# Squares of a Hadamard stage computed by ScalarE instead of VectorE, with the step order of all engines laid out anew

## The edit

The square of the ReLU's result, a product of the tile with itself on VectorE, becomes a second activation of ScalarE that works in place and signals a new semaphore. VectorE waits for that semaphore and begins with sum and difference; it drains its own pipeline before them only from the third pair on. The step lists of all five engines are replaced: the step of the square leaves VectorE's stream and joins ScalarE's, and the steps of all stages are interleaved in a new order. Of the lists, the last lines of TensorE and ScalarE are shown here.

```diff
 TURNS = {
     "PE": (
...
-        "b2 c1 b4 c2 b4 c2 b6 c2 b6 c1 b1 c1 b4 c1 b1 c1 b3 c8"
+        "a2 b1 c1 b1 c1 a1 b3 a2 c1 a1 c1 a6 c3 b6 c2 b4 c1 b2 c1 b3 c1 b2 c2 b1 c2 b6 c1 b3 c1 b4 c12"
...
     "ACT": (
...
-        "b1 c8 s11 r12"
+        "c12 s11 r12"
...
+        b_squared = sem("b_squared")
...
+            def square_pair(b, p):
+                act.wait_ge(b_relu, HC * b + p + 1)
+                act.activation(sqB[:, p % 2, :, :].rearrange("p h c -> p (h c)"),
+                               sqB[:, p % 2, :, :].rearrange("p h c -> p (h c)"), ACT.Square).then_inc(b_squared, 1)
...
                     relu_pair(b, 0)
                     yield
+                    square_pair(b, 0)
+                    yield
                     for p in range(1, HC):
                         relu_pair(b, p)
+                        yield
+                        square_pair(b, p)
                         yield
                         square_high(b, p - 1)
                         yield
...
-            def square(b, p):
-                dve.wait_ge(b_relu, HC * b + p + 1)
-                dve.tensor_tensor(sqB[:, p % 2, :, :], sqB[:, p % 2, :, :], sqB[:, p % 2, :, :], ALU.mult)
-
             def sum_and_difference(b, p):
-                dve.drain()
+                dve.wait_ge(b_squared, HC * b + p + 1)
+                if p >= 2:
+                    dve.drain()
...
                     for p in range(HC):
-                        square(b, p)
-                        yield
                         sum_and_difference(b, p)
                         yield
```

More of the change, by code:

```diff
@@ L41 @@
     "PE": (
[5 rows of a table removed]
[5 rows of a table added]
     ),
     "ACT": (
[6 rows of a table removed]
[6 rows of a table added]
     ),
     "DVE": (
[7 rows of a table removed]
[7 rows of a table added]
     ),
     "POOL": (
-        "a3 b1 a3 c1 b1 a1 r1 a1 r1 a1 c1 b1 a2 r2 a1 c1 b1 r2 c1 r2"
+        "a3 b1 a3 c1 b1 a2 r2 a1 c1 b1 a2 r2 a1 c1 b1 r2 c1 r2"
     ),
     "SP": (
-        "a2 c2 a2 c1 a1 r1 a1 c1 r1 s16 r1 s12 r2"
+        "a1 c1 a1 c1 a2 c1 a2 r1 c1 r1 s16 r1 s12 r2"
     ),
```

## The computation

```python
def hbitlinear(x, w, bits):
    xh = fwht(x)                  # Hadamard transform of the last dimension
    xq = act_quant(xh, bits)      # 8 bits, one scale for each row
    wq = weight_quant(w)          # ternary
    return jnp.einsum('bsh,oh->bso', xq, wq)

def _L0_ffn_ref(hidden_states, w_up, w_down):   # w_up 1024 x 512, w_down 512 x 1024
    h = hbitlinear(hidden_states, w_up, ACT_BITS)
    h = jnp.square(jax.nn.relu(h))
    out = hbitlinear(h, w_down, ACT_BITS)
    return out

x = x + jnp.tanh(g_xattn[0]) * _L0_xattn_ref(_layernorm(x), fside, ctx)    # quantised SwiGLU
x = x + jnp.tanh(g_ffn[0]) * _L0_ffn_ref(_layernorm(x), L0_ffn_w_up, L0_ffn_w_down)
x = x + jnp.tanh(g_xattn[1]) * _L1_xattn_ref(_layernorm(x), ctx, Wq, bq, Wk, bk)   # attention
x = x + jnp.tanh(g_ffn[1]) * _L1_ffn_ref(_layernorm(x), ...)               # 32 experts, top 4
```

## Baseline

| | |
|---|---|
| median of two runs | 1264.33 us |
| profiled execution: its own time | 1266.05 us |
| profiled execution: span of the trace | 1264.2 us |
| busy share of the span: TensorE, VectorE, ScalarE | 89%, 63%, 47% |
| mean granted clock of TensorE | 0.943 |

### Profiler output for the unedited kernel

One profiled execution on the slowest core, in us unless ns is written; L12 is line 12 of the kernel. 1 busy time (PEld: TensorE's weight loads), 2 busy tenths in 40 slices (PEclk: granted clock), 3 DMA queues, 4 the chain that ended last, 5 costly groups with the idle time before them and its releaser, 6 DMA issues.

```text
span 1264.2 us, 16350 instructions
## 1 busy us (share of the span) xinstructions
PE 1119.3 (89%) x6436; PEld 668.2 (53%) x6436; DVE 802.2 (63%) x1411; ACT 589.1 (47%) x887; POOL 164.0 (13%) x163
## 2 busy tenths in 40 slices
PE   3548989789889767999999997999999999999993
PEld 2325455455454233444444444777777787785441
DVE  4577888987988954332441223777767766763765
ACT  3745674874777654430220213555555555552210
POOL 0000010001000000000057600000000000000775
PEclk8669899889899897999999998999999999999997
DMA  8150140035005126750035533999999999994776
GB/s 326 50 182 17 34 150 17 34 118 202 14 1 170 47 62 162 245 230 1 1 134 208 194 100 117 290 312 300 276 328 313 288 270 285 271 245 149 215 229 214
DMA packets 181388, 215.03 MB, mean 170 GB/s; under 512 B 90816, under 2 KB 126272, under 8 KB 180800
## 3 DMA queue, kind: packets, MB, share of 16 engines
q1 hardware_dynamic: 171072, 180.43, 47.7%
q0 software_dynamic: 10240, 33.56, 8.1%
HBM read 125.62 MB, written 67.37 MB: 153 GB/s over the span
## 4 chain that ended last, share of the span: by engine, by line
PE 50%; DMA 4%; DVE 2%; POOL 2%; issue 1%; ACT 1%; DVEq 0%; POOLq 0%
PE banks L1361 20%; PE banks L1316 13%; PE banks L1373 10%; PE banks L1340 7%; DMA rows_mem<-expert_rows,small_u 3%; POOL rows_mem L678 2%; DVE X L1920 1%; DMA expert_rows<-arena 1%; PE banks L1297 0%; DVE arena L1883 0%; ACT X L928 0%; DVE arena L1851 0%; DVE arena L1727 0%; DVEq L1922 0%; DVE X L1859 0%
## 5 line engine op out<-in xcount | busy, mean ns | idle before, releaser
L1361 PE MATMUL banks<-rows_mem,arena 128*128 128x256 f16 (+1 forms) x2304 | 259.2, 274 | 6.6 <-DVE arena L1883 5.7
L1361 PEld LDWEIGHTS banks<-rows_mem,arena 128*128 128x128 f16 (+1 forms) x2304 | 235.5, 107 | 32.8 <-issue 7.3
L1316 PE MATMUL banks<-rowsT_mem,arena 128*128 128x512 f16 x924 | 205.2, 383 | 8.1 <-DVE arena L1745 6.0
L1316 PEld LDWEIGHTS banks<-rowsT_mem,arena 128*128 128x128 f16 x924 | 90.8, 99 | 120.1 <-DVE arena L1745 6.8
L678 POOL DMA_INDIRECT rows_mem<-expert_rows,small_u x64 | 70.8, 1106 | 463.0 <-DMA expert_rows<-arena 443.8
L1373 PE MATMUL banks<-arena 128*128 128x512 f16 (+1 forms) x576 | 129.7, 379 | 0.4 <-DVE arena L1903 0.4
L1340 PE MATMUL banks<-arena 128*128 128x512 f16 x528 | 114.8, 379 | 0.8 <-DVE arena L1854 0.8
L958 ACT ACTIVATE arena<-banks 128x512 f32<-128x512 f32 x44 | 26.2, 595 | 178.1 <-PE banks L1316 178.1
L1851 DVE SCALAR_TENSOR_TENSOR arena<-banks,arena 128x512 f32<-128x512 f32 x44 | 30.4, 691 | 96.9 <-ACT arena L958 95.8
L1373 PEld LDWEIGHTS banks<-arena 128*128 128x128 f16 (+1 forms) x576 | 56.2, 98 | 61.9 <-issue 0.8
L990 ACT ACTIVATE arena<-banks 128x256 f32<-128x256 f32 (+1 forms) x96 | 36.8, 384 | 108.0 <-PE banks L1361 106.1
(11 more groups left out here) (200 smaller groups left out, 1557.5 us busy)
## 6 DMA issues: line engine op xcount, KB each, us to landing
dispatched_rows<-arena SPq DMA_DIRECT2D x4, 4096.0 KB, 15.5
expert_rows<-arena SPq DMA_DIRECT2D x32, 512.0 KB, 5.6
rows_mem<-in_L_ffn_w_gate_dram SPq DMA_DIRECT2D x16, 704.0 KB, 6.2
rows_mem<-in_L_ffn_w_up_dram SPq DMA_DIRECT2D x16, 704.0 KB, 7.8
arena<-in_L_ffn_w_gate_dram SPq DMA_DIRECT2D x16, 704.0 KB, 5.4
arena<-in_L_ffn_w_up_dram SPq DMA_DIRECT2D x16, 704.0 KB, 7.1
shared_pairs<-arena SPq DMA_DIRECT2D x3, 2816.0 KB, 24.0
rows_mem<-in_L_ffn_w_down_dram SPq DMA_DIRECT2D x16, 512.0 KB, 4.5
```

What stands on the lines that cost most here:

```text
L1316: last = pe.matmul(bank[gate_bank(b, c) + w], wt[:, wp, j, c * P:(c + 1) * P], XRT[:, b, xp, j, :], start=(n == 0 and j == 0), stop=(n == ...
L1361: last = pe.matmul(bank[2 + c][0:fn, w * CAP:(w + 1) * CAP], wt[:, wp, j, f0:f0 + fn], erT[s][:, xp, j, :], start=(n == 0 and j == 0), sto ...
```

## Expected

No single engine was taken to bound the front, but step orders and hand-overs; 2 us from the last batch plus some 7 from the earlier three, less 3 given back to ScalarE, made 6 us: 1258 us, between 1246 and 1269.

## Timing with the edit

Change in run time: +0.84%.

The changed kernel took 1275.14 us (two runs, 1274.9 to 1275.38) against 1264.33 us before: ratio 1.0084, 95% interval 1.0060 to 1.0109. So the change makes the kernel slower by 0.5 to 0.8%, some 7 to 11 us. 6 us faster, 1258 us, had been predicted.

A forecast was written before the change was run, and what follows sets the result against it.

The forecast's parts named there:

- What the operations cost: Front: 16 squares of 1214 ns, 19.4 us, leave VectorE; 16 activations, about 16.5 us, come onto ScalarE.
- No single engine bounds the front; orders and hand-overs do: Front of the program: VectorE, TensorE and ScalarE are loaded together; fixed step orders and hand-overs between engines bound it.
- The sum: Whole kernel: 2 us from the last batch, some 7 us from the earlier three, 3 us given back: 6 us saved.
- 7 us in the earlier batches "through less waiting and a freer VectorE": First three batches: some 7 us saved, though other work hides much of the gain; TensorE's low-parts wait is 11.0 us.
- The give-back to ScalarE: Later ScalarE work: 3 us of the saving is lost again.
- 2 us from the last batch, "which nothing else overlaps": Last batch: pairs 3.64 us apart would need about 3.1 us on ScalarE, 0.5 us less each, about 2 us saved.
- The other side as it was named: Stages a and c: ScalarE becomes late by most of 16.5 us, VectorE's freed time stays idle; about 1270 us.
- The range: Whole kernel: time between 1246 and 1269 us, with chance 0.91 of staying within 2%.

## Afterwards

### Why the prediction was wrong

The kernel became slower, by 0.5 to 0.8% (1275.14 us against 1264.33, and 1273.74 against 1266.45 in a second measurement), because the new step order puts a few steps of stage a (the first part of the block, whose end decides when the following batch can start) behind steps of other stages. The moved squares bring no gain to set against that. With those few steps of the first three batches put back into place, and the squares left on ScalarE, the kernel took 1266.93 us beside 1266.45 before (ratio 1.0013, interval 1.0000 to 1.0026), 6.8 us less than the changed kernel on the same chip.

Point by point:

- **What the operations cost: right.** 16 squares of 1214 ns leave VectorE, and 16 activations, put at about 16.5 us, arrive on ScalarE; they took 1057 ns each, 16.9 us. The Trainium skill, in "ScalarE: Activation LUTs", section "Rules for kernel authors", advises VectorE for a multiplication, up to about three times as fast per element in bf16 with a single source. For this f32 product of a tile with itself the traces differ: ScalarE was faster, 1057 against 1214 ns.
- **No single engine bounds the front; orders and hand-overs do: right, and then not followed.** That sentence made the order the thing to be costed. The sum had no term for it: it took the new lists as neutral, or as help. This is the step that failed. In the second batch the spread of stage a's column scales over the columns, whose operand was ready at 162.78 us, stood in TensorE's list behind transposes of quantised integers and a down product of the Hadamard part, and the scaling of the columns in VectorE's list behind the add of that product: 3.97 us from the reciprocal of the scales to the scaling, before 0.74. With these steps put forward in the second and third batch, it was 0.74 us again in the second and 1.23 in the third (2.42 in the changed kernel, 1.17 before), and the add that ends stage a of the last batch started at 386.7 us, for 391.7 in the changed kernel and 384.2 before. In the first batch, where no square has run yet, stage a already ended 3.2 us late; the old lists for that batch, on three engines, brought it back to 78.8 us for 81.7. What each of these two mends gives to the whole time was not told apart by the times, only by the traces; both together gave the 6.8 us.
- **7 us in the earlier batches "through less waiting and a freer VectorE": not there.** Even in the old order, with only the square moved, the kernel took 1268.87 us against 1266.47 (ratio 1.0025, interval 1.0010 to 1.0040). TensorE's wait for VectorE's low f16 parts of the sums in the Hadamard part did fall, from 11.0 to 2.1 us, but its wait for ScalarE's roundings in stage a rose from 13.4 to 20.4 us. The give-back to ScalarE had been put at 3 us; by that one wait it was 7. The time that came free on VectorE did not come back as a shorter kernel. The old lists were not laid out anew for the moved square, so this prices the move in that order alone. The Trainium skill, in "Perfetto Trace Analysis", section "Optimizing Scalar/DVE Operations", says that moving work to ScalarE may make sense if VectorE is saturated. Here VectorE was busy 318 of 390 us, 82%, and the move alone made the kernel 0.25% slower.
- **2 us from the last batch, "which nothing else overlaps": not there.** The sum had put the pairs of hidden blocks at 3.1 us, the time of three operations of ScalarE, for 3.64 before. But steps of the attention part stand in that stretch too. With only the square moved, ScalarE also made an attention exponential of 0.67 us in each of the last two pairs, and they came at 4.20 and 3.60 us; in the changed kernel, where TensorE makes attention products between them, at 3.59 and 3.32. The new order did shorten the stretch from the last batch's first up product to its last add: 47.9 us for 50.8 before, and 50.5 with only the square moved. By the end of the front nearly all of that was gone: from the add that ends the last batch's stage a to ScalarE's table load for the first SiLU of the shared expert it was 128.6 us in the changed kernel (129.3 in a second trace), 129.0 before and 128.6 with only the square moved.
- **The other side as it was named,** ScalarE late in stages a and c by most of 16.5 us, about 1270 us: the direction was right and the mechanism is seen with the old order, where the move cost some 3 us in all. The larger part of the loss was the order, which no sentence priced.
- **The range,** 1246 to 1269 us, did not hold the time: it was drawn around the operation that moved, while 3.2 us of the delay in the trace came in a batch in which that operation had not yet run.

What stays open: the size of the loss within 0.5 to 0.8% (the ratio was 1.0084 in one measurement and 1.0054 in another; the intervals overlap from 1.0060 to 1.0073), and which steps of the old first-batch lists bring back its 3 us. In the traces 2.2 us of them are there when VectorE starts its product with the SiLU (57.60 us in the changed kernel, 55.39 before, 55.16 with the old lists put back); the rest comes behind it. Moving the two SiLU halves of that batch together on ScalarE alone gave nothing (1.0056 for 1.0043 without it), and there VectorE's list still had a step of the ternary weights ahead of the product.

### What to carry to other kernels

When a change comes with a new static order, cost the order first: find the chain that starts the next batch (here the steps of stage a), and look in each engine's new list for what now stands ahead of its steps and for whom those wait. Moving an operation from a busy engine to a freer one is worth no more than the waits that it takes off that chain, less those that it adds on the new engine; the list of waits before the change shows the first, and what the second will be depends on what else the new engine's list holds there. A step that is moved in one engine's list may have to be moved in the lists of its partners too, or the wait only changes its place, as it did here in the first batch.

### What the runs showed of the hardware

A wait can cost a second time through TensorE's clock. In the changed kernel TensorE idled 3.86 us in the second batch before the integers of stage a's second product, and the granted clock was 0.50, the lower of its two levels (1.2 GHz), from 172 to 178 us; four transposes there took 1.12 us. Before, with the same steps and no such gap, the granted clock was 1.00 (2.4 GHz) from 160 to 178 us, and four of them took 0.66 us. Little of that reached the chain here, 0.8 us at most: the transposes followed each other at 1.56 us in both kernels, at the pace of ScalarE's roundings, and from the first of these roundings to ScalarE's last copy of the integers it was 7.42 us for 6.62 before. The windows view before (window, us, busy us of TensorE, its weight loads, VectorE, ScalarE and GpSimd, then the granted clock, DMA share and GB/s):

```profile
167.00:173.00 6.00, 3.56 (x22) 2.08 (x20) 5.53 (x13) 5.83 (x12) 0.00 (x0) 1.00 0.00 0
```

and in the changed kernel, in the same columns:

```profile
168.00:172.00 4.00, 0.21 (x1) 0.00 (x0) 3.69 (x5) 1.08 (x3) 0.00 (x0) 0.97 0.00 0
172.00:178.00 6.00, 4.72 (x19) 3.65 (x20) 4.45 (x14) 5.14 (x11) 1.01 (x1) 0.50 0.00 0
```

The Trainium skill, in "TensorE: Matmul & The Clock Gate", Part 1, tells that idling throttles the array to 1.2 GHz and activity releases it to 2.4. These rows agree: 0.50 behind the gap of 3.86 us, 1.00 without it.
